# An attention pass that stores its running maxima to DRAM, in a four-layer graph network kernel

## The chip, the cores and the metric

The kernel runs on one core of one Trainium2 chip. The metric is the time of one execution on the device in microseconds (us). The median of three runs is shown, and beside it the time of the one execution that the profiler recorded.

## The reference, cut to what matters

The program applies four graph layers, one after the other, to 12,500 nodes of 64 features with 212,500 edges, which are sorted by destination. Only the last layer, an attention layer, is touched by the change:

```python
# _L3_gnn_ref, cut
w1, w2, w3 = features @ W1, features @ W2, features @ W3
logits = w1[target] - w2[source] + d          # d: a small MLP of the edge's three attributes
seg_max = jax.ops.segment_max(logits, target, num_segments=m)
e = jnp.exp(logits - seg_max[target])
denom = jax.ops.segment_sum(e, target, num_segments=m)
a = e / denom[target]
out = jax.ops.segment_sum(a * (w3[source] + d), target, num_segments=m)
```

## The kernel before, in words

The edge list is padded to 1,664 chunks of 128 edges and cut into two halves of 832 chunks. The attention pass works on both halves at once: rows 0 to 63 of a tile hold the 64 features for edges of the first half, rows 64 to 127 for edges of the second. A group `c` is eight chunks, four of each half, so it is one tile of 128 rows and 512 columns (`GCOLS`). There are 208 groups (`GROUPS`), in 104 loop turns (`TURNS`) of two; `h` is the parity of the group and picks one of two buffers.

For each group the maximum over the edges of one destination is a running maximum. VectorE scans the logits in order of the edges (L1474), and `mask` adds a large negative number where a new destination begins. The result is `mm[:, h, 1:GCOLS+1]`. The sums of the exponentials and of the weighted values are scans too (L1497, L1506), scaled by the exponential of the change of the maximum. The sums of a node are right at its last edge, so the rows of the two sums are turned back, edges to partitions, and a matmul with a one-hot of last edges (`ends`) collects them for the nodes (L1808), which VectorE adds to `agg` (L1156).

One destination, the border, can have edges in both halves. Its maximum at its last edge in the second half is needed after the pass, to join the two parts. Before the change it comes out of TensorE: the maxima of every group are transposed (`turn_maxima`, four transposes, L1860), ScalarE copies the half that belongs to the second half of the edges out of PSUM (`maxima_back`, L917), and four matmuls with one column of `star_sel` each add them up in one PSUM column (`star`, L1804). `star_sel` is one only at the border's last edge.

The order on each engine is written out by hand, and semaphores join the engines:

- TensorE, group `c`: `values(c)` (L1869, L1872), `turn_back(c-1)` (L1848, L1851), `logits(c+1)` (L1817, L1823, L1834), with `turn_maxima(c-1)` inside `logits`, between the gathered half and the `w1` half. Eight calls of `collect` for group `c-2`, each with its L1808 and every second one with its L1804, lie between these.
- VectorE, group `c`: the scan of the maximum (L1474), the two differences (L1478, L1481), the exponent (L1482), the one-hots `spread` of group `c+1` (L1442, twice), `ends` of group `c-1` (L1451, twice), the scans of the sums (L1497, L1506) and the product (L1500), with eight adds to `agg` (L1156) between them. Before L1474 it waits that the transposes of group `c-2` have read `mm` (`m_turned`).
- ScalarE, group `c`: the copy of eight columns of gather indices (L925), the copies of the turned sums of group `c-1` (L911, L913), two exponentials (L929, L931), and the copy of the turned maxima (L917). Only that last copy raises `rows_ready`, for which the collecting matmuls wait.
- GpSimd: eight gathers for each group (L650), which start when L925 has given the indices.
- SyncE (SP): twelve loads for each group, `attention_loads`: eight windows of `w1_table` (L594, 32 KB each), `dt_in` from `edge_d` (L595, 256 KB), `dst_ab` (L600, 512 KB) and `mask` (L603, twice 128 KB). The loads of group `c` start when `values(c-2)` is done (`values_ready`), and `logits(c)` and the one-hots of `c` wait for all twelve (`in3`).

Ahead of the pass VectorE prepares whole rows of destinations (L1414 to L1432) while SP already loads for groups 0 and 1. Behind it VectorE joins the two parts of the border (L1526 on).

Of the kernel before, what the change touches and what calls it, by code (L numbers as in the profile page):

```python
# [17 lines left out]
D = 64  # L18
P = 128
# [7 lines left out]
HALF = EDGES // 2  # L27
# [126 lines left out]
def build(nc, a):  # L154
# [3 lines left out]
    with ctx:  # L158
        def sb(name, shape, dt=F32):
            return ctx.enter_context(nc.sbuf_tensor(name, shape, dt))  # L160

        def sem(name):
            return ctx.enter_context(nc.semaphore(name))

        def dram(name, shape, dt=F32):
            return nc.dram_tensor(name, shape, dt).ap()
# [4 lines left out]
        edge_d = dram("edge_d", [P, HALF])  # L171
        mask_d = dram("mask_d", [2, HALF])
        x_d = dram("x_d", [NP, D])
        a_d = dram("a_d", [(ENTRIES + 1) * ENTRY])
# [31 lines left out]
        mlp_b = sb("mlp_b", [P, 2, 3])  # L206
        centred = sb("centred", [P, 2])
        small = sb("small", [P, 16])
        stats = sb("stats", [D, N_NODES // BN_CHUNK, 6])
# [52 lines left out]
        os_rows = [x.rearrange("p (j s w) -> p j s w", j=4, s=2) for x in (sflat[:, 0:GROUP * P], part(GROUP * P))]  # L262
        m_rows = [sflat[:, 1024 + 256 * x:1280 + 256 * x].rearrange("p (j w) -> p j w", j=4) for x in range(2)]
        assert at[0] <= NP, at[0]
# [45 lines left out]
        value = psum[:, 2, :]  # L310
        o_back, s_back, m_back = psum[:, 3, :], psum[:, 4, :], psum[:, 3, :]
        star = psum[0:D, 7, 0:1]
        dense = [psum[:, 2 + x, :] for x in range(2)]
# [78 lines left out]
        turned_back = sem("turned_back")  # L392
        o_copied = sem("o_copied")
        m_turned = sem("m_turned")
        rows_ready = sem("rows_ready")
# [32 lines left out]
        def _(sp):  # L428
# [155 lines left out]
            sp.wait_ge(reloaded, 64)  # L584

            def attention_loads(c, h):
                begin = nc.values_load_multi_w_load_instructions(
                    base[0:1, bass.ds(c * GROUP, GROUP)], engines=[mybir.EngineType.SP], min_val=0, max_val=N_NODES,
                    skip_runtime_bounds_check_because="destinations are nodes")[1]
                if not (isinstance(c, int) and c < 2):  # L590

                    sp.wait_ge(values_ready, c - 1)
                for k in range(GROUP):
                    sp.dma_start(w1_win[:, h * GROUP + k, :], w1_table[bass.ds(begin[k], P), :]).then_inc(in3[h], 16)  # L594
                sp.dma_start(dt_in[:, h, :], edge_d[:, bass.ds(c * GCOLS, GCOLS)]).then_inc(in3[h], 16)  # L595
                if not (isinstance(c, int) and c < 2):

                    sp.wait_ge(spread_ready, 2 * (c - 1))
                    sp.wait_ge(shift_ready, c - 1)
                sp.dma_start(dst_ab[:, h], a["dst_rows"][:, bass.ds(c * GCOLS + 1, GCOLS)].partition_broadcast(P))\  # L600
                    .then_inc(in3[h], 16)
                for s in range(2):
                    sp.dma_start(mask[s * D:(s + 1) * D, h, :],  # L603
                                 mask_d[s:s + 1, bass.ds(c * GCOLS, GCOLS)].partition_broadcast(D)
                                 .rearrange("p a c -> p (a c)")).then_inc(in3[h], 16)

            for t in turns(sp, TURNS):
                for h in range(2):
                    c = 2 * t + h
                    attention_loads(c, h)  # L610


            rows = a["out"][0:(STEPS - 1) * SC, :].rearrange("(i b p) d -> i p b d", b=SB, p=P)
# [101 lines left out]
        def _(act):  # L715
# [189 lines left out]
            def sums_back(c, x):  # L905

                act.wait_ge(turned_back, c + 1)
                if not (isinstance(c, int) and c < 2):

                    act.wait_ge(summed, PASS0(7) + (c - 1) * GROUP)  # L910
                act.copy(os_rows[x][:, :, :, 0:64], o_back.rearrange("p (j s w) -> p j s w", j=4, s=2))\  # L911
                    .then_inc(o_copied, 1)
                act.copy(os_rows[x][:, :, :, 64:128], s_back.rearrange("p (j s w) -> p j s w", j=4, s=2))  # L913

            def maxima_back(c, x):
                act.wait_ge(m_turned, c + 1)
                act.copy(m_rows[x], m_back.rearrange("p (j s w) -> p j s w", j=4, s=2)[:, :, 1, :])\  # L917
                    .then_inc(rows_ready, 1)

            for t in turns(act, TURNS):  # L920
                for h in range(2):
                    c = 2 * t + h

                    act.wait_ge(values_ready, c + 1)
                    act.copy(idx[:, 0, 8 * h:8 * h + 8], src_i[:, bass.ds((t + 1) * K + 8 * h, 8)]).then_inc(idx_ready, 1)  # L925
                    if not at_start(c):
                        sums_back(c - 1, 1 - h)
                    act.wait_ge(shift_ready, c + 1)
                    act.activation(rr, rr, ACT.Exp).then_inc(factor_ready, 1)  # L929
                    act.wait_ge(excess_ready, c + 1)  # L930
                    act.activation(pp, pp, ACT.Exp).then_inc(p_ready, 1)  # L931
                    if not at_start(c):
                        maxima_back(c - 1, 1 - h)
            sums_back(GROUPS - 1, 1)
            maxima_back(GROUPS - 1, 1)

# [7 lines left out]
        def _(dve):  # L944
# [463 lines left out]
            for h in range(2):  # L1408
# [12 lines left out]
            own.wait()  # L1421
            own.step(dve.tensor_scalar(star_sel, dst_i[:].rearrange("p (c s) -> p c s", s=2)[:, :, 1], border, None,
                                       ALU.is_equal))
            own.wait()
            link(dve.tensor_tensor(star_sel, star_sel, weight[:].rearrange("p (c s) -> p c s", s=2)[:, :, 1], ALU.mult))
            link(dve.scalar_tensor_tensor(pd, dst_i[:], iota_p[:], dst_l[:], ALU.add, ALU.subtract))
# [5 lines left out]
            dve.memset(ss[:, 1, GCOLS - 1:GCOLS], 0.0).then_inc(star_ready, 1)  # L1432
            dve.wait_ge(star_ready, 1)

            def spread_out(c, h, t, s):
# [18 lines left out]
            def attention_group(t, h):  # L1454
# [14 lines left out]
                if not (isinstance(c, int) and c < 2):  # L1469

                    dve.wait_ge(m_turned, c - 1)
                dve.wait_ge(in3[h], 16 * IN3 * (t + 1))
# [52 lines left out]

            dve.wait_ge(fix_pe, 1)  # L1526
            m_a, f_a, f_b = fix[0:D, 0:1], fix[0:D, 2:3], fix[0:D, 3:4]
# [3 lines left out]
            link(dve.scalar_tensor_tensor(m_a, mm[0:D, 1, GCOLS:GCOLS + 1], cut, hold, ALU.mult, ALU.add))  # L1531
            link(dve.tensor_copy(fix[0:D, 1:2], star))
            link(dve.tensor_tensor(fix[0:D, 6:7], m_a, fix[0:D, 1:2], ALU.max))
# [8 lines left out]
            dve.sem_inc(fix_dve, 1)  # L1542
            dve.wait_ge(fix_pe, 2)
            link(dve.tensor_copy(fix[:, 8:11], fix_ps[:, 0:3]))
# [9 lines left out]
        def _(pe):  # L1554
# [239 lines left out]
            pe.wait_ge(star_ready, 1)  # L1794
            pe.matmul(star, zeros_b[:, 0:64], zeros_b[:, 0:1], start=True, stop=False)

            def collect(c, x, k):
# [3 lines left out]
                if k == 0:  # L1801
                    pe.wait_ge(rows_ready, c + 1)
                if s == 1:
                    pe.matmul(star, m_rows[x][:, j, :], star_sel[:, bass.ds(c * 4 + j, 1)], start=False, stop=False)  # L1804
                if k % 4 == 0:
# [4 lines left out]

            def logits(c, t, h, between, halfway=None):

# [5 lines left out]
                for s in range(2):  # L1818
                    for j in range(4):
# [5 lines left out]
                        if j == 3:  # L1825
                            between()
                if halfway:
                    halfway()
                for s in range(2):
# [11 lines left out]
            def turn_back(c, h, between):  # L1841
# [11 lines left out]
                between()  # L1853

            def turn_maxima(c, h):

                pe.wait_ge(o_copied, c + 1)
                settle(pe)
                for j in range(4):
                    last = pe.transpose(m_back[:, j * P:(j + 1) * P], mm[:, h, 1 + j * P:1 + (j + 1) * P], ident[:])  # L1860
                last.then_inc(m_turned, 1)

# [16 lines left out]
            for t in turns(pe, TURNS, tail=1):  # L1879
                for h in range(2):  # L1880
# [12 lines left out]
                    if not (isinstance(c, int) and c == GROUPS - 1):  # L1893
                        logits(c + 1, t + h, 1 - h, between,
                               None if at_start(c) else lambda: turn_maxima(c - 1, 1 - h))
                    else:
                        turn_maxima(c - 1, 1 - h)
                    while not at_start(t) and collected[0] < GROUP:
# [3 lines left out]
            turn_back(GROUPS - 1, 1, lambda: None)  # L1902
            turn_maxima(GROUPS - 1, 1)
            for k in range(GROUP):
                collect(GROUPS - 1, 1, k)
            pe.matmul(star, zeros_b[:, 0:64], zeros_b[:, 0:1], start=False, stop=True).then_inc(fix_pe, 1)

            pe.wait_ge(fix_dve, 2)
# [55 lines left out]
```

## Time and profile before

| what | value |
|---|---|
| median of three runs | 16477.82 us (16471.98 to 16481.75) |
| the profiled execution, its own time | 16483.96 us |
| its span, first to last instruction | 16481.9 us |
| attention pass, logits of group 0 to the last add | about 13886.6 to 16410.8 us of the span |
| TensorE busy in the span | 12520.9 us (76%) |
| VectorE, ScalarE, GpSimd busy | 10474.9, 3016.0, 11388.8 us |

Busy time of TensorE is modelled: matmuls are pipelined, so 100% says that no gap was seen, not that each matmul is at its shortest. The start times of the matmuls and the chain of waits say how far apart they really are.

### The profile page before, as it was taken

The numbers are of one execution on the slowest core, as the hardware profiler recorded it, in microseconds if no ns is written. First come the engines' busy times: TensorE is split into PE (matmuls) and PEld (weight loads), VectorE is DVE, ScalarE is ACT, GpSimd is POOL, SyncE is SP. The second block draws the span as 40 slices with busy tenths as digits, with TensorE's granted clock in tenths as the row PEclk, the third lists the DMA queues.
The fourth block names the chain that finished last, engine by engine and source line by source line (L and its number), as shares of the span: only waits on it lengthen the run. The fifth ranks groups of instructions, "written<-read, shape, count | busy, mean of one in ns | idle before, by whom it ended". The sixth has DMA issues, their size and how long they took to land.

```text
span 16481.9 us, 281541 instructions
## 1 busy us (share of the span) xinstructions
PE 12520.9 (76%) x54826; PEld 6948.6 (42%) x54826; DVE 10474.9 (64%) x32727; ACT 3016.0 (18%) x4249; POOL 11388.8 (69%) x11204
## 2 busy tenths in 40 slices
PE   5666333336988888788888888888566667999998
PEld 3333222223333433444454445334222225777776
DVE  6666333335556555667767775666655556888888
ACT  0000000001000000133323332332222222222222
POOL 5777666666776677467767776777677774777775
PEclk9999999999998899799989997998555556999998
DMA  7811111114664566477767775666111113555564
GB/s 298 337 26 22 9 9 9 9 9 136 187 188 138 173 191 190 108 236 237 235 191 236 240 227 165 197 196 167 34 33 33 33 33 93 153 152 152 152 153 121
DMA packets 1508268, 2269.30 MB, mean 138 GB/s; under 512 B 728651, under 2 KB 932811, under 8 KB 1488940
## 3 DMA queue, kind: packets, MB, share of 16 engines
q1 hardware_dynamic: 1065744, 1740.76, 32.8%
q0 software_dynamic: 417280, 476.00, 14.7%
q10 hardware_dynamic: 24348, 42.84, 0.7%
q8 instruction: 289, 4.73, 0.1%
q14 instruction: 607, 4.97, 0.1%
HBM read 1926.62 MB, written 331.85 MB: 137 GB/s over the span
## 4 chain that ended last, share of the span: by engine, by line
PE 56%; DVE 16%; issue 14%; POOL 6%; DVEq 4%; DMA 4%; ACT 1%; POOLq 0%; SPq 0%; ACTq 0%
PE psum L1651 16%; PE psum L1635 13%; DVE wide L1232 7%; POOL ring L650 5%; PE psum L1808 4%; PE psum L1707 3%; PE psum L1710 3%; PE psum L1714 3%; PE psum L1834 3%; DVE ring L1142 3%; PE psum L1823 2%; DVEq L1159 2%; DVE agg L1156 2%; DMA ring<-table,idx 2%; PE psum L1595 2%
## 5 line engine op out<-in xcount | busy, mean ns | idle before, releaser
L650 POOL DMA_INDIRECT ring<-table,idx x10592 | 10479.0, 989 | 4042.0 <-issue 3052.8
L1635 PE MATMUL psum<-ring 128*64 128x128 f32 (+1 forms) x17856 | 4249.2, 346 | 3058.3 <-issue 1559.7
L1156 DVE TENSOR_TENSOR agg<-psum,agg 64x128 f32 (+1 forms) x10592 | 3000.5, 283 | 3356.9 <-PE psum L1635 2978.7
L1635 PEld LDWEIGHTS psum<-ring 128*64 128x64 f32 (+1 forms) x17856 | 2504.6, 181 | 5536.0 <-issue 4175.2
L1651 PE MATMUL psum<-xn_flat,stage 128*64 128x512 f32 (+3 forms) x8820 | 4066.7, 588 | 7.8 <-DMA xn_flat<-a_d 4.9
L1142 DVE TENSOR_SCALAR ring<-iota,dst_l,weight 128x128 f32<-128x128 f32 x7264 | 2570.1, 355 | 737.6 <-issue 514.6
L1651 PEld LDWEIGHTS psum<-xn_flat,stage 128*64 128x64 f32 (+1 forms) x8820 | 1321.8, 172 | 1347.5 <-issue 1303.0
L722 ACT COPY idx<-src_i 128x16 int32 (+1 forms) x558 | 112.8, 202 | 7098.0 <-PE psum L1635 7041.2
L1232 DVE RECIPROCAL wide<-wide 128x512 f32<-128x512 f32 x416 | 1389.9, 3341 | 0.6
L674 POOL DMA_INDIRECT a_d<-wide x544 | 857.8, 1577 | 536.6 <-DMA a_d<-wide 504.0
L1714 PE MATMUL psum<-hist_hi,stage 128*128 128x98 bf16 x3344 | 798.5, 243 | 408.6 <-DVE hist_hi L1281 395.4
L1312 DVE TENSOR_SCALAR wide<-psum,wide 128x128 f32<-128x128 f32 x544 | 190.4, 350 | 1228.0 <-PE psum L1731 1228.0
L1280 DVE TENSOR_SCALAR stage<-iota_b,hist_f 128x128 bf16<-128x128 bf16 x3344 | 880.9, 263 | 1.4
L1714 PEld LDWEIGHTS psum<-hist_hi,stage 128*128 128x128 bf16 x3344 | 329.7, 100 | 1279.2 <-DVE hist_hi L1281 824.0
L1281 DVE TENSOR_SCALAR hist_hi<-iota_b,hist_f 128x98 bf16<-128x98 bf16 x3344 | 859.2, 257 | 0.0
L804 ACT ACT_TABLE_LOAD x416 | 533.7, 1283 | 1068.9 <-DVE wide L1234 1064.9
L1710 PE MATMUL psum<-wide,blk 128*128 128x512 f32 x832 | 551.1, 749 | 42.3 <-ACT wide L794 36.3
L1707 PE MATMUL psum<-wide,mlp 6*128 6x512 f32 (+1 forms) x832 | 574.7, 778 | 2.9 <-ACT wide L804 1.3
L1142 DVE TENSOR_SCALAR ring<-iota,dst_l 128x128 f32<-128x128 f32 x1664 | 467.7, 281 | 143.5 <-PE psum L1635 134.5
L798 ACT ACT_TABLE_LOAD x415 | 532.4, 1283 | 9.3 <-issue 0.7
L804 ACT ACTIVATE wide<-wide,mlp_b 128x512 f32<-128x512 f32 x416 | 338.2, 813 | 989.1 <-DVE wide L1234 986.6
L1834 PE MATMUL psum<-wide 128*64 128x128 f32 x3328 | 495.6, 283 | 0.0
(249 smaller groups left out, 11880.5 us busy)
## 6 DMA issues: line engine op xcount, KB each, us to landing
xn_flat<-a_d SPq DMA_DIRECT2D x1960, 512.0 KB
a_d<-wide SPq DMA_DIRECT2D x9, 25088.0 KB, 175.7
ring<-table,idx POOLq DMA_INDIRECT x10592
wide<-in_dst_rows SPq DMA_DIRECT2D x208, 512.0 KB
stage<-table SPq DMA_DIRECT2D x490, 128.0 KB
wide<-w_table SPq DMA_DIRECT2D x1664, 32.0 KB
wide<-edge_d SPq DMA_DIRECT2D x208, 256.0 KB
wide<-mask_d SPq DMA_DIRECT2D x416, 128.0 KB
```

What stands on the lines that cost most here:

```text
L650: pool.indirect_dma_start(gathered[:, k, 0:PASS_WIDTH[q]], None, table, bass.IndirectOffsetOnAxis(ap=idx[:, x, k:k + 1], axis=0))\
L804: act.activation((e_z, e_out)[par], e_y, ACT.Gelu, bias=mlp_b[:, par, 2:3], scale=mlp_b[:, par, 1:2]).then_inc(e_act, 1)
L1142: dve.tensor_scalar(onehot[:, k % ONEHOTS, :], iota[:], dst_l[:, bass.ds(col, 1)], scale, ALU.is_equal, ALU.mult).then_inc(onehot_ready, 1)
L1156: dve.tensor_tensor(to, (window3[k % 2] if q == 7 else window[k % 4])[0:w], to, ALU.add).then_inc(added, 1)
L1232: own.step(dve.reciprocal(e_sd, e_sd))
L1280: dve.tensor_scalar(hist_lo[:, k % HIST_RING, :], iota_b[:], hist_f[:, 0, k:k + 1], None, ALU.is_equal)
L1635: pe.matmul(window[k % 4][0:w], gathered[:, k, 0:w], onehot[:, k % ONEHOTS, :], start=True, stop=True)\
L1651: last = pe.matmul(dense[x][0:w, 0:cols], t_ring(job % SLOTS, w)[:, j, :], a_ring[:, e % SLOTS, j, 0:cols], start=job == 0 and j == 0, sto ...
L1707: pe.matmul(e_prod, w, x, start=True, stop=True).then_inc(e_mm, 1)
L1710: pe.matmul(e_var, blk[:], e_sq, start=True, stop=True).then_inc(e_mm, 1)
L1714: pe.matmul(hist, hist_lo[:, k % HIST_RING, :], hist_hi[:, k % HIST_RING, :], start=False, stop=False)\
L1834: last = pe.matmul(to, w1_win[:, h * GROUP + k, :], spread[:, 4 * s + j, :], start=False, stop=k == GROUP - 1, skip_group_check=True)
```

## The change

The transposes of the maxima, their copy out of PSUM and the matmuls with `star_sel` are taken out. In their place ScalarE issues one DMA for each group, behind its second exponential, that stores the group's maxima (128 rows of 512 floats, 256 KB) to a new DRAM tensor `m_d`. VectorE's scan waits for the store of group `c-2` in place of the transposes. `rows_ready` is raised by the second of the two copies of the sums.

Which column of `m_d` is the border's is counted ahead of the pass: VectorE counts the edges of the second half that belong to the border, a one-column matmul adds the count over the partitions, VectorE subtracts one (`star_at`), and SP waits for that (`star_known`) before its first attention load. After all loads SP waits for all stores and fetches the one column of 64 floats into `star`.

```diff
@@ SyncE, ahead of the attention loads
             sp.wait_ge(reloaded, 64)
 
+            sp.wait_ge(star_known, 1)
@@ SyncE, after them
+            at = nc.values_load_multi_w_load_instructions(
+                star_at[0:1, 0:1], engines=[mybir.EngineType.SP], min_val=0, max_val=HALF - 1,
+                skip_runtime_bounds_check_because="an edge of the second half")[1][0]
+            for h in range(2):
+                sp.wait_ge(m_stored[h], 16 * TURNS)
+            sp.dma_start(star[:], m_d[D:P, bass.ds(at, 1)], allow_slow_non_contiguous=True).then_inc(star_loaded, 16)
@@ ScalarE, sums_back
-                act.copy(os_rows[x][:, :, :, 0:64], o_back.rearrange("p (j s w) -> p j s w", j=4, s=2))\
-                    .then_inc(o_copied, 1)
-                act.copy(os_rows[x][:, :, :, 64:128], s_back.rearrange("p (j s w) -> p j s w", j=4, s=2))
-
-            def maxima_back(c, x):
-                act.wait_ge(m_turned, c + 1)
-                act.copy(m_rows[x], m_back.rearrange("p (j s w) -> p j s w", j=4, s=2)[:, :, 1, :])\
+                act.copy(os_rows[x][:, :, :, 0:64], o_back.rearrange("p (j s w) -> p j s w", j=4, s=2))
+                act.copy(os_rows[x][:, :, :, 64:128], s_back.rearrange("p (j s w) -> p j s w", j=4, s=2))\
                     .then_inc(rows_ready, 1)
@@ ScalarE, the group
                     act.activation(pp, pp, ACT.Exp).then_inc(p_ready, 1)
-                    if not at_start(c):
-                        maxima_back(c - 1, 1 - h)
+                    act.dma_start(m_d[:, bass.ds(c * GCOLS, GCOLS)], mm[:, h, 1:GCOLS + 1]).then_inc(m_stored[h], 16)
@@ VectorE, ahead of the pass
+            count = small[:, 6:7]
+            link(dve.tensor_scalar(star_sel, dst_i[:].rearrange("p (c s) -> p c s", s=2)[:, :, 1], border, None,
+                                   ALU.is_equal))
+            link(dve.tensor_reduce(count, star_sel, AX.X, ALU.add))
+            dve.memset(small[:, 7:8], 1.0).then_inc(star_counted, 1)
...
             dve.wait_ge(star_ready, 1)
+            dve.wait_ge(star_counted, 2)
+            dve.tensor_scalar(star_at[:], star_count, -1.0, None, ALU.add).then_inc(star_known, 1)
@@ VectorE, the group
-                    dve.wait_ge(m_turned, c - 1)
+                    dve.wait_ge(m_stored[h], 16 * t)
@@ TensorE
+            pe.wait_ge(star_counted, 1)
+            pe.matmul(star_count, small[:, 6:7], small[:, 7:8], start=True, stop=True).then_inc(star_counted, 1)
...
-                if s == 1:
-                    pe.matmul(star, m_rows[x][:, j, :], star_sel[:, bass.ds(c * 4 + j, 1)], start=False, stop=False)
...
-                if halfway:
-                    halfway()
...
-            def turn_maxima(c, h):
-                pe.wait_ge(o_copied, c + 1)
-                settle(pe)
-                for j in range(4):
-                    last = pe.transpose(m_back[:, j * P:(j + 1) * P], mm[:, h, 1 + j * P:1 + (j + 1) * P], ident[:])
-                last.then_inc(m_turned, 1)
```

## Rows read from the trace of the kernel before

**Rows 1.** Busy time by stretch: PE, PEld, DVE, ACT, POOL, clock, DMA share, GB/s.

```profile
13920.00:14320.00 400.00, 400.00 (x2924) 292.70 (x2924) 344.76 (x665) 89.91 (x201) 291.43 (x265) 1.00 0.57 152
14320.00:16370.00 2050.00, 2050.00 (x14977) 1499.70 (x14974) 1768.85 (x3403) 457.70 (x1021) 1632.36 (x1363) 1.00 0.60 152
```

**Rows 2.** Chain of waits: its lines in 14000 to 16300, and single pieces.

```profile
by line: PE psum L1808 26.2%; PE psum L1834 18.1%; PE psum L1823 16.4%; PE psum L1872 9.7%; PE psum L1817 7.1%; PE psum L1869 7.1%; PE psum L1848 4.9%; PE psum L1851 3.6%; PE psum L1860 3.6%; PE psum L1804 3.2%
```

```profile
15003.08 0.20 PE psum L1804 x2
...
15004.56 1.02 PE psum L1823 x8
...
15007.43 0.44 PE psum L1860 x4
...
15016.61 1.02 PE psum L1823 x8
```

**Rows 3.** Who waited for whom in 14000 to 16300: total us, times, longest.

```profile
ACT idx L925 <- PE psum L1872: 1095.5, 191, 5.7
...
DVE agg L1156 <- PE psum L1808: 275.7, 478, 0.8
```

**Rows 4.** GpSimd's gathers in 13920 to 14290, then in 14320 to 16370.

```profile
L650 POOL DMA_INDIRECT ring<-table,idx x247 | 272.1, 1101 | 99.5 <-issue 66.1 <-ACT idx L925 33.4
```

```profile
L650 POOL DMA_INDIRECT ring<-table,idx x1363 | 1634.1, 1199 | 419.6 <-issue 393.7 <-ACT idx L925 25.9
```

**Rows 5.** Timeline of one group: gathers and the VectorE scans beside them.

```profile
15006.35 1.27 DVE L1497 TENSOR_TENSOR_SCAN wide<-wide 128x512 f32<-128x512 f32 x1
...
15006.45 1.92 POOL L650 DMA_INDIRECT ring<-table,idx  x1 [0.30 <-issue]
...
15011.19 1.28 DVE L1474 TENSOR_TENSOR_SCAN wide<-wide,psum 128x512 f32<-128x512 f32 x1
...
15011.55 0.94 POOL L650 DMA_INDIRECT ring<-table,idx  x1 [0.30 <-issue]
```

**Rows 6.** SP's DMA queue (packets, MB, share): 12016 to 12030, then 13920 to 16370.

```profile
q1 hardware_dynamic: 144, 0.26, 5.1%
...
edge_d<-wide SPq DMA_DIRECT2D x1, 256.0 KB
```

```profile
q1 hardware_dynamic: 351781, 266.67, 43.1%
```

**Rows 7.** Half microseconds when the loads have landed, early and late; columns of rows 1.

```profile
14121.00:14121.50 0.50, 0.50 (x11) 0.48 (x8) 0.50 (x3) 0.00 (x0) 0.20 (x2) 1.00 0.09 33
16206.00:16206.50 0.50, 0.50 (x9) 0.33 (x8) 0.50 (x3) 0.00 (x0) 0.36 (x1) 1.00 0.17 58
```

**Rows 8.** Timeline: TensorE's first use of those loads, early and late.

```profile
14124.13 1.02 PE L1817 MATMUL psum<-wide,ident 128*128 128x512 f32 x2
```

```profile
16208.20 1.02 PE L1817 MATMUL psum<-wide,ident 128*128 128x512 f32 x2
```

**Rows 9.** Timeline of the start of the attention pass.

```profile
13872.21 3.99 SPq L594 DMA_DIRECT2D wide<-w_table  x8
...
13886.33 0.06 DVE L1432 MEMSET wide<- 128x1 f32 x1
...
13886.65 2.07 PE L1817 MATMUL psum<-wide,ident 128*128 128x512 f32 x2
...
13895.29 3.98 SPq L594 DMA_DIRECT2D wide<-w_table  x8
...
13907.30 2.07 PE L1817 MATMUL psum<-wide,ident 128*128 128x512 f32 x2 [4.21 <-DMA wide<-mask_d]
```

**Rows 10.** Timeline of the end of the pass.

```profile
16390.06 0.63 ACT L931 ACTIVATE wide<-wide 128x512 f32<-128x512 f32 x1
...
16401.95 0.58 ACT L911 COPY wide<-psum 128x512 f32<-128x512 f32 x1 [11.01 <-PE psum L1851]
...
16404.23 0.79 PE L1808 MATMUL psum<-ring,wide 128*128 128x128 f32 x2 [0.46 <-ACT stage L917]
```

More of the change, by code:

```diff
@@ L172, in build @@
         mask_d = dram("mask_d", [2, HALF])
+        m_d = dram("m_d", [P, HALF])
         x_d = dram("x_d", [NP, D])
@@ L207, in build @@
         centred = sb("centred", [P, 2])
+        star = sb("star", [D, 1])
+        star_at = sb("star_at", [1, 1], I32)
         small = sb("small", [P, 16])
@@ L262, in build @@
         os_rows = [x.rearrange("p (j s w) -> p j s w", j=4, s=2) for x in (sflat[:, 0:GROUP * P], part(GROUP * P))]
-        m_rows = [sflat[:, 1024 + 256 * x:1280 + 256 * x].rearrange("p (j w) -> p j w", j=4) for x in range(2)]
         assert at[0] <= NP, at[0]
@@ L310, in build @@
         value = psum[:, 2, :]
-        o_back, s_back, m_back = psum[:, 3, :], psum[:, 4, :], psum[:, 3, :]
-        star = psum[0:D, 7, 0:1]
+        o_back, s_back = psum[:, 3, :], psum[:, 4, :]
+        star_count = psum[0:1, 7, 0:1]
         dense = [psum[:, 2 + x, :] for x in range(2)]
@@ L392, in build @@
         turned_back = sem("turned_back")
-        o_copied = sem("o_copied")
-        m_turned = sem("m_turned")
+        m_stored = [sem("m_stored0"), sem("m_stored1")]
+        star_counted = sem("star_counted")
+        star_known = sem("star_known")
+        star_loaded = sem("star_loaded")
         rows_ready = sem("rows_ready")
@@ L931, in _ @@
                     act.activation(pp, pp, ACT.Exp).then_inc(p_ready, 1)
-                    if not at_start(c):
-                        maxima_back(c - 1, 1 - h)
+                    act.dma_start(m_d[:, bass.ds(c * GCOLS, GCOLS)], mm[:, h, 1:GCOLS + 1]).then_inc(m_stored[h], 16)
             sums_back(GROUPS - 1, 1)
-            maxima_back(GROUPS - 1, 1)
             act.wait_ge(fix_dve, 1)
@@ L1421, in _ @@
             own.wait()
[L1422 to L1425, printed above, removed]
+            count = small[:, 6:7]
[3 more added lines that the diff above has]
+            dve.memset(small[:, 7:8], 1.0).then_inc(star_counted, 1)
             link(dve.scalar_tensor_tensor(pd, dst_i[:], iota_p[:], dst_l[:], ALU.add, ALU.subtract))
@@ L1522, in _ @@
             dve.wait_ge(scans_done, GROUPS)
-            dve.wait_ge(fix_pe, 1)
+            dve.wait_ge(star_loaded, 16)
             m_a, f_a, f_b = fix[0:D, 0:1], fix[0:D, 2:3], fix[0:D, 3:4]
@@ L1531, in _ @@
             link(dve.scalar_tensor_tensor(m_a, mm[0:D, 1, GCOLS:GCOLS + 1], cut, hold, ALU.mult, ALU.add))
-            link(dve.tensor_copy(fix[0:D, 1:2], star))
+            link(dve.tensor_copy(fix[0:D, 1:2], star[:]))
             link(dve.tensor_tensor(fix[0:D, 6:7], m_a, fix[0:D, 1:2], ALU.max))
@@ L1542, in _ @@
             dve.sem_inc(fix_dve, 1)
-            dve.wait_ge(fix_pe, 2)
+            dve.wait_ge(fix_pe, 1)
             link(dve.tensor_copy(fix[:, 8:11], fix_ps[:, 0:3]))
@@ L1794, in _ @@
             pe.wait_ge(star_ready, 1)
-            pe.matmul(star, zeros_b[:, 0:64], zeros_b[:, 0:1], start=True, stop=False)
+            pe.wait_ge(star_counted, 1)
+            pe.matmul(star_count, small[:, 6:7], small[:, 7:8], start=True, stop=True).then_inc(star_counted, 1)
             def collect(c, x, k):
@@ L1809, in collect, with logits @@
                     .then_inc(summed, 1)
-            def logits(c, t, h, between, halfway=None):
+            def logits(c, t, h, between):
                 pe.wait_ge(in3[h], 16 * IN3 * (t + 1))
@@ L1893, in _ @@
                     if not (isinstance(c, int) and c == GROUPS - 1):
[L1894 to L1897, printed above, removed]
+                        logits(c + 1, t + h, 1 - h, between)
                     while not at_start(t) and collected[0] < GROUP:
@@ L1902, in _ @@
             turn_back(GROUPS - 1, 1, lambda: None)
-            turn_maxima(GROUPS - 1, 1)
             for k in range(GROUP):
                 collect(GROUPS - 1, 1, k)
-            pe.matmul(star, zeros_b[:, 0:64], zeros_b[:, 0:1], start=False, stop=True).then_inc(fix_pe, 1)
             pe.wait_ge(fix_dve, 2)
```

## The prediction, made before the changed kernel was run

> **What bounds the kernel now.** I read four views, in this order.
>
> The busy time by stretch comes first [rows 1]. The change touches only the attention pass. From 13920 to 16370 TensorE is busy all the time at a granted clock of 1.00, VectorE for 86% and ScalarE for 22%. A busy TensorE is modelled, so this alone proves nothing.
>
> The chain of waits comes second [rows 2]. In the pass it names TensorE's lines and nothing else. The same matmuls come back after 16.61 - 4.56 = 12.05 us, which is the period of a group. L1860, the transposes of the maxima, holds 3.6% of it, which is 0.43 us, and the single piece shows 0.44. L1804, the star matmuls, hold 3.2%, which is 0.39 us: one of the four calls in a group costs 0.20, the one behind the transposes L1851, and the rest is about 0.06 each.
>
> Third, who waits for whom [rows 3]. ScalarE idles 5.7 us of each period at L925. VectorE waits 275.7 / 191 = 1.44 us in each group for collecting matmuls of TensorE. So both follow TensorE. VectorE's own work is 344.76 / 400 x 12.05 = 10.4 us [rows 1].
>
> Fourth, GpSimd, the engine that could be a hidden bound [rows 4]. Its 8 gathers with the gaps called issue take (272.1 + 66.1) / 30.9 groups = 10.95 us in the early stretch, and it waits another 1.1 us for its indices. In the late stretch they take (1634.1 + 393.7) / 170.4 = 11.90 us, and hardly a wait is left. Yet TensorE runs the same number of instructions in a microsecond in both, 7.31 [rows 1]. So the gathers don't set the period: with 1.1 us to spare it is no shorter. TensorE's own instructions set it.
>
> **The change part by part.**
>
> *Taken from TensorE.* Each group loses L1860 (0.44) and four L1804 (0.39), 0.83 in all by the chain. The matmuls with 64 output rows can overlap a small neighbour, so some of the 0.06 pieces may give nothing back. If only the 0.20 and the transposes count it is 0.64. I take 0.78, near the chain's value, as the chain is made of start times. Over 206 groups: 206 x 0.78 = 161 us, with bounds 132 and 171. The period would be 11.27 us.
>
> *Do the others follow to 11.27?* VectorE's 10.4 us fit, and its 1.44 us of waiting shrink to about 0.7. The waits are at adds that follow collecting matmuls, which themselves come earlier. It stays close behind TensorE but not ahead of it.
>
> *Taken from ScalarE:* the copy L917, which nothing but the collecting matmuls two groups later waited for. Nothing in the steady state is gained. *Added to it:* one DMA issue for a group behind L931. No ScalarE issue is in the trace of this pass. Nothing behind it in the queue is due before the next L925, for which ScalarE idles 5.7 us, so anything from 0.3 to 2 us is covered, and I cost it at nothing.
>
> *VectorE's new wait.* L1474 of group c waits for the store of group c-2. That store is issued about 6 us into its own group, so it has some 17 us at the new period before it is awaited. The queue behind that wait would be all of VectorE's group, and TensorE behind it. It would need a landing of over 17 us, while the twelve loads of a group, with their issue, take 12 [rows 9]. Nothing.
>
> *The store's traffic.* This is the price that isn't plain. The nearest row is the store of the same size from the edge stage [rows 6]: SP's queue took 5.1% of 14 us, so 0.71 us on each of the 16 engines, for a store of 256 KB and few other packets. The upper bound is the pass itself: 43.1% of 2450 us over 204 groups is 5.2 us for the 1280 KB that SP loads in a group, so 256 KB at that rate cost 1.04 us. The store starts just as SP's big loads (edge_d, dst_rows, masks) do.
>
> What do these loads hide behind? In the late stretch the DMA engines go quiet at about 16206.5 [rows 7] and TensorE needs the data at 16208.20 [rows 8], so 1.7 us are left. In the early stretch it is 14124.13 - 14121.5 = 2.6 us. Between the start of a group's loads (end of `values`) and their use lie one whole period and the part up to L1817, so 0.78 + 0.20 = 0.98 us of it goes away. Late, 0.72 us are left, and a store at 0.71 to 1.04 us takes all of it or 0.3 us too much; early 1.6 us are left and nothing happens. A wait in one group gives the next group's loads more time, so about half of an excess is paid. For some 150 late groups: 0 to 0.16 us each, 0 to 24 us. The engines also have the same gathers in less time, so I double the upper end to 50 and take 20 us.
>
> The Trainium skill (DMA: Bandwidth & Descriptors, section "Issuing engines are not separate DMA queues") says that DMAs started by any engine run on the same 16 DMA engines and interleave, so that issuing from ScalarE saves only sequencer time. That speaks against counting the store as free because it has a queue of its own. By that rule the loads are pushed out by the store's share, as reckoned above; if the queue were separate the 20 us would be 0.
>
> *GpSimd's port.* A gather issued within L1497, a scan that reads two SBUF tiles, takes 1.92 us; one within L1474, which reads PSUM for one of its inputs, takes 0.94 [rows 5]. So how long eight gathers take hangs on where they fall between VectorE's instructions, and that explains 10.95 early and 11.90 late. The Trainium skill (GPSIMD Engine Reference, section 1, Specifications) says that its SBUF interfaces are shared with VectorE, with contention from instructions with two SBUF inputs, and the trace agrees. If the gathers stay at 11.90 they would bound the period (a rival below). With a wait for the indices in each group they start afresh at the same place, as in the early stretch, and need 10.95, less than 11.27.
>
> *The start of the pass.* Here the change costs time. SP now waits for `star_known` before its first load. Before, its loads for group 0 started at 13872.21, beside VectorE's preparation, which ends at 13886.33; TensorE started at 13886.65 [rows 9]. Now they start only after that preparation (the row sum in place of the product on the same 832 columns is taken as equal), the counting matmul, the subtraction and SP's register read, some 1.5 us: 13887.9. From first load to the use of the last one it takes 13907.30 - 13895.29 = 12.0 us in the same rows. That makes 13899.9, 13.3 us later. With the gathers of the first turn nearly done it may be quicker, down to 9 us, so 10.3 to 13.3; I take 12. The loads of group 1 follow 7 us behind and group 2's start with `values(0)`, both as before, so nothing of it is won back.
>
> *The end.* The last group's L1860 and L917 go: L911 starts at 16401.95 and the first collecting matmul at 16404.23 [rows 10], of which the two copies need about 1.1, so 1.1 to 1.2 us are won; with the last L1804 about 2 us. The column fetch is covered: the last store is issued behind L931 at 16390.06, and store and fetch have 20 us until VectorE asks.
>
> **The sum.** The profiled execution took 16483.96. It is -161 (TensorE), +20 (loads late), +12 (start), -2 (end): 16353. The median of the runs is 6 us under the profiled one, so **16347 us**, 0.8% less.
>
> **The rivals.**
>
> 1. *The loads become the bound* more than reckoned. For: late slack of only 0.72 us, and engines near 60% busy on average. Against: the price from the edge stage just fits. If the store pushes the landing out by 2 us, the excess is 1.3, half of it for 150 groups is 98 us, and the time is about 16425.
> 2. *GpSimd becomes the bound.* For: 11.90 us in the late stretch. Against: 10.95 where it starts from the indices. If it stays at 11.90, the late 170 groups gain 0.15 each (26) and the early 36 gain 0.78 (28): 16478 - 54 + 10 = about 16434.
> 3. *It doesn't do what it says*: the modelled busy time hides another wait of TensorE and the period stays at 12.05. Then only the start shows: about 16488. Against: start times, not ends, give the pieces of the chain.
> 4. *Slower:* the stores push the landings of `attention_loads` beyond what TensorE can wait. Net 151 us must be eaten (161 less 10), which is 0.73 in each of 206 groups, at half the excess 1.46, so the store must delay the landing by more than 0.72 + 1.46 = 2.2 us, three times its 0.71. At 3 us it is about 16478 + 10 - 161 + 206 x 1.14 = 16562.
>
> **How the numbers follow.** Forecast 0.62, with its own range 16316 (171 us gained, no wait for loads, start 10) to 16408 (132 gained, 50 of waits, start 13); rival 1 0.17; rival 2 0.12; rival 3 0.04; rival 4 0.05. The range 16316 to 16440 takes in the first three. A change of 0.2% (33 us) is about what this measurement can tell from none. Faster by more than that: 0.91, within it 0.05, slower 0.04.
>
> **What would show it.** Right: no L1860 or L1804, period 11.2 to 11.4 between the same matmuls, TensorE still 100% busy, VectorE's waits for L1808 under 0.8 us a group, ScalarE's idle at L925 near 5 us, pass starting about 12 us later. Wrong: idle of L1817 released by a load or of L1823 by a gather, gathers at 11.9 us a group with no wait for L925, L1474 released by the store. The forecast fails if the landings after 14300 are pushed out by well over 1 us.

## The result and the profile after

The changed kernel takes 16292.64 us, median of four runs (16284.83 to 16298.64), against 16475.82 for the kernel before (the median of four runs; the table above has three of them). The ratio is 0.9888, 95% interval 0.9871 to 0.9905. That is 183 us less, where 131 were forecast. The time lies outside the stated range, whose lower end was 16316. On another chip the same kernel gave 0.9893 (0.9876 to 0.9909).

The profiled execution took 16287.49 us, 196.5 less than that of before. Not all of it belongs to the change. VectorE's preparation of the attention pass (the subtraction on 128 x 1664) starts at 13857.0 and in the kernel before at 13875.4, and all up to there is untouched. From that instruction to the end it is 2428.7 us now and 2606.5 before, so 177.8 us less. This stretch of one profile is the sharper measure, and I use it below as "pass and tail".

Busy time by stretch, as in [rows 1]:

```profile
13920.00:14320.00 400.00, 399.93 (x2742) 279.94 (x2738) 372.23 (x722) 83.43 (x180) 310.86 (x290) 1.00 0.70 189
14320.00:16170.00 1850.00, 1847.58 (x12608) 1292.60 (x12607) 1716.09 (x3319) 384.69 (x830) 1396.42 (x1329) 1.00 0.72 188
```

TensorE is still the busy one, VectorE is at 93% (before 86%), and the DMA share went from 0.60 to 0.72. The chain of waits of the kernel after, from one group's first matmul of the logits (L1825) to the next group's, with the middle left out:

```profile
15000.14 0.86 PE psum L1825 x2
15001.00 1.02 PE psum L1831 x8
...
15010.35 0.22 PE psum L1816 x2
15010.57 0.44 PE psum L1857 x4
15011.01 0.22 PE psum L1816 x2
15011.23 0.86 PE psum L1825 x2
```

The group's period is 15011.23 - 15000.14 = 11.09 us; it was 12.05 [rows 2]. L1816 is the collecting matmul, L1808 before. The place to look at is behind the transposes L1857. In the kernel before the same place, with a star matmul in between, read so (its chain of waits, one piece of it is in [rows 2]):

```profile
15001.83 0.59 PE psum L1848 x4
15002.42 0.22 PE psum L1808 x2
15002.64 0.44 PE psum L1851 x4
15003.08 0.20 PE psum L1804 x2
15003.28 0.42 PE psum L1808 x2
```

So 0.62 us behind the transposes became 0.22. The star matmul's own 0.20 went, and the collecting matmul behind it fell from 0.42 to 0.22. The same lines show such a step for the transposes: four of them took 0.59 us behind a matmul of 64 columns (L1872, just ahead of L1848) and 0.44 behind a collecting matmul.

Who waits for whom from 13920 to 16170 (total us, times, longest), as in [rows 3]:

```profile
ACT idx L933 <- PE psum L1870: 1574.7, 202, 8.7
...
DVE agg L1162 <- PE psum L1816: 93.9, 194, 0.9
...
PEld psum L1825 <- DMA wide<-mask_d: 5.9, 19, 0.9
```

VectorE's wait for collecting matmuls fell from 1.44 to 93.9 / 202 = 0.46 us a group. TensorE now waits for a group's loads 19 times, 5.9 us in all; the same view of the kernel before has no such wait. GpSimd's gathers, early and late as in [rows 4]:

```profile
L663 POOL DMA_INDIRECT ring<-table,idx x268 | 288.1, 1075 | 82.6 <-issue 76.8 <-ACT idx L933 5.8
```

```profile
L663 POOL DMA_INDIRECT ring<-table,idx x1329 | 1397.3, 1051 | 453.9 <-issue 373.2 <-ACT idx L933 80.6
```

The busy time with the gaps called issue is, early, (288.1 + 76.8) / 33.5 = 10.9 us for a group's gathers; late it is (1397.3 + 373.2) / 166.1 = 10.7, against 11.9 late before. The start of the pass, as in [rows 9]:

```profile
13868.55 0.15 DVE L1442 TENSOR_SCALAR star_at<-psum 1x1 int32<-1x1 f32 x1 [0.56 <-PE psum L1805]
...
13869.74 3.99 SPq L600 DMA_DIRECT2D wide<-w_table  x8
...
13880.86 2.08 PE L1825 MATMUL psum<-wide,ident 128*128 128x512 f32 x2 [12.42 <-DMA wide<-mask_d]
```

The first load is issued 1.8 us after VectorE's last memset (13867.93), and TensorE starts 11.1 us after that load. The first scan of the pass comes 29.4 us after the preparation's start, before the change 17.7: 11.7 us lost.

The sum for pass and tail: start +11.7, 206 groups x (11.093 - 12.047) = -196.5, late loads +10 (mean period 11.142 against the median 11.093), end -3.4 (from the last scan of the maximum to the end of the kernel 94.0 us, before 97.4). That is -178.

### The profile page after: what moved, and what is told of

It is laid out like the page before. It is cut to its first block, busy times and chain, and to the rows that moved or that the text cites. A ratio compares the mean times of both kernels' runs of the same rounds, so it can differ in the third digit from the quotient of the medians.

```text
span 16285.7 us, 275945 instructions
## 1 busy us (share of the span) xinstructions
PE 12312.4 (76%) x52330; PEld 6720.4 (41%) x52330; DVE 10467.2 (64%) x32729; ACT 2938.4 (18%) x4041; POOL 11182.0 (69%) x11204
## 4 chain that ended last, share of the span: by engine, by line
PE 55%; DVE 16%; issue 14%; POOL 5%; DVEq 4%; DMA 4%; ACT 1%; SPq 1%; POOLq 0%; ACTq 0%
PE psum L1660 16%; PE psum L1644 14%; DVE wide L1238 7%; POOL ring L663 5%; PE psum L1816 4%; PE psum L1716 3%; PE psum L1719 3%; PE psum L1723 3%; DVE ring L1148 3%; PE psum L1840 3%; PE psum L1831 2%; DVEq L1165 2%; DVE agg L1162 2%; DMA ring<-table,idx 2%; PE psum L1604 2%
## 5 line engine op out<-in xcount | busy, mean ns | idle before, releaser
L663 POOL DMA_INDIRECT ring<-table,idx x10592 | 10272.3, 970 | 4063.5 <-issue 3039.2
L1840 PE MATMUL psum<-wide 128*64 128x128 f32 x3328 | 494.7, 282 | 0.0
```

The source lines that it names most:

```text
L663: pool.indirect_dma_start(gathered[:, k, 0:PASS_WIDTH[q]], None, table, bass.IndirectOffsetOnAxis(ap=idx[:, x, k:k + 1], axis=0))\
L1840: last = pe.matmul(to, w1_win[:, h * GROUP + k, :], spread[:, 4 * s + j, :], start=False, stop=k == GROUP - 1, skip_group_check=True)
```

## The experiments

All are told by their ratio to the kernel before on the same chip, and by pass and tail of their profile, which leaves the scatter of the earlier stages out. The first two kernels leave the border's maximum incomplete, and the third leaves out the transposes that it is made from.

**One star matmul out.**

```diff
-                if s == 1:
+                if s == 1 and k != 3:
                     pe.matmul(star, m_rows[x][:, j, :], star_sel[:, bass.ds(c * 4 + j, 1)], start=False, stop=False)
```

> The kernel before without one of the four star matmuls of a group, the one behind the transposes L1851 (the border's maximum is then incomplete). Theory A, my reading of the changed kernel's chain: that matmul also takes away the cheap place behind the transposes, where a collecting matmul costs 0.22 us and not 0.42, so it costs 0.20 + 0.20 = 0.40 us a group and the kernel gains 206 x 0.40 = 82 us (period 11.65). Rival B, the sum of the prediction: it costs its own piece of the chain, 0.20, so 41 us (period 11.85).

Ratio 0.9948 (0.9935 to 0.9962), 86 us; pass and tail 2524.9, 82 less than before. The period is 11.645, so 0.40 us less, and the chain shows theory A as it stands:

```profile
15000.08 0.22 PE psum L1808 x2
15000.30 0.44 PE psum L1851 x4
15000.74 0.22 PE psum L1808 x2
15000.96 0.86 PE psum L1817 x2
```

**The other three out** (`if k == 3` in the same place).

> The kernel before without the other three star matmuls of a group (the border's maximum is then incomplete). Theory A: each costs 0.06 us or less, since it overlaps its neighbours, so 0.12 to 0.18 a group and 25 to 37 us. Rival: the price of all four is spread evenly over them, then three quarters of 0.39 to 0.50, so 60 to 77 us.

Ratio 0.9983 (0.9974 to 0.9992), 28 us; pass and tail 2579.6, 27 less; period 11.928, 0.12 less for all three. Theory A. Two of them gave back their 0.06 us each. The one in the middle of the 64-column matmuls gave nothing back: eight L1823 took 1.02 us around it and take 1.02 without it. The kernel before, and this run:

```profile
15006.00 0.64 PE psum L1823 x5
15006.64 0.06 PE psum L1804
15006.70 0.32 PE psum L1823 x3
```

```profile
15010.20 1.02 PE psum L1823 x8
```

**The transposes out.**

```diff
-                for j in range(4):
-                    last = pe.transpose(m_back[:, j * P:(j + 1) * P], mm[:, h, 1 + j * P:1 + (j + 1) * P], ident[:])
-                last.then_inc(m_turned, 1)
+                pe.sem_inc(m_turned, 1)
```

> The kernel before without the four transposes of the maxima; ScalarE's copy and the star matmuls stay, so they add up other numbers. Theory A and the prediction: 0.44 us a group, 91 us (period 11.61). Rival: the copies and waits around them held TensorE up too, then more than 110 us.

Ratio 0.9948 (0.9934 to 0.9961), 86 us; pass and tail 2513.9, 93 less; period 11.607, 0.44 less, as forecast. The three add up: 0.40 + 0.12 + 0.44 = 0.96, against 0.954 for the whole change.

**The new tensors declared and not used**, in the kernel before.

> The kernel before with the three new tensors (m_d in DRAM, star and star_at in SBUF) declared and unused, nothing else changed. The changed kernel's profile reaches the attention pass 18 us earlier than the one of before, in stages that the change does not touch. Theory A: that is scatter between executions, so the time is that of before within 5 us and the start of the pass moves by some us either way. Rival: other addresses make the earlier stages faster, then 10 to 18 us faster.

Ratio 1.0003 (0.9994 to 1.0012): nothing. Its profile still reaches the preparation at 13853.5, 22 us before that of the kernel before, with the same program up to there. So an early start by the 18 us of the changed kernel's profile is no more than the scatter of the stages ahead; 21 runs of the kernel before on this chip go from 16466.5 to 16511.5. Its pass and tail is 2602.6, where the kernel before, the same work on another chip, has 2606.5: differences of 4 us in pass and tail say nothing.

**The changed kernel again, as a base on the chip of the next three.**

> The changed kernel itself, beside the three below on one chip. 183 us under the kernel before, as measured already; the interval then was 156 to 213.

Ratio 0.9893 (0.9876 to 0.9909), pass and tail 2429.3, which repeats 2428.7.

**No store.**

```diff
-                    act.dma_start(m_d[:, bass.ds(c * GCOLS, GCOLS)], mm[:, h, 1:GCOLS + 1]).then_inc(m_stored[h], 16)
+                    act.sem_inc(m_stored[h], 16)
```

> The changed kernel without its store in each group; ScalarE raises the semaphore itself and the one column is fetched from edge_d, so the border is joined with a wrong maximum. Theory A: the store's traffic costs only where loads land late, about 0.05 us a group in the changed kernel (period 11.14 by its scans against 11.09 for TensorE's work), so 5 to 12 us faster than the changed kernel. Rival, the prediction: it costs 20 us or more of late loads.

Ratio 0.9889 (0.9872 to 0.9905), pass and tail 2431.3: 2 us more than with the store, so no difference. The waits for loads are there without it too:

```profile
PEld psum L1825 <- DMA wide<-mask_d: 7.5, 20, 0.7
```

Both theories miss. The store costs nothing that can be seen. The loads are late in a few groups without it too, so it is not the store that makes them late. The kernel before, at 12.05 us a group, has no such wait, which points to the shorter period; no run tests that by itself.

**Two stores** (a second `dma_start` to a tensor `m2_d`, both waited for).

> The changed kernel with each store issued twice, to two tensors, so 512 KB a group are written. Theory A, from the prediction's slack: the loads land another 0.7 us later, the slack of the late groups (about 0.7 us before the store) is then overdrawn by about 0.7, of which half is paid: 0.3 to 0.4 us in most of 206 groups, 40 to 80 us slower than the changed kernel, with TensorE waiting for the loads at L1825. Rival: the DMA engines at 71% take it in their gaps, then under 15 us.

Ratio 0.9895 (0.9878 to 0.9911), pass and tail 2434.5: 5 us more than with one. ScalarE's queue then holds 12.9% of the DMA engines:

```profile
q10 hardware_dynamic: 57312, 104.36, 12.9%
```

That is about 1.4 us an engine and group for 512 KB, so the price of the bytes was right (0.71 for one). What they push out is not: the rival's number holds. That the engines take the bytes in their gaps fits their mean share of 0.72 in the changed kernel, and is a reading, not a test.

**The wait for star_known behind the loads.**

```diff
-            sp.wait_ge(star_known, 1)
             def attention_loads(c, h):
...
+            sp.wait_ge(star_known, 1)
             at = nc.values_load_multi_w_load_instructions(
```

> The changed kernel with SP's wait for star_known moved behind the attention loads, ahead of the register read, so the first loads run beside VectorE's preparation again. Theory A: the start costs 12 us in the changed kernel (TensorE's first logits came 12.8 us after the preparation's last operation, before 0.3), all of it comes back: 11 to 13 us faster than the changed kernel. Rival: the first groups wait for something else and less than 5 us come back.

Ratio 0.9892 (0.9875 to 0.9908), no different in whole runs. In the profile the first scan comes 17.5 us after the preparation's start, 29.2 in its base, and pass and tail is 2417.9, 11.4 us less. In the profile the start's price is as theory A says. Whole runs don't show it: the medians are 16273.33 and 16273.74, and the scatter of the stages ahead is larger than 11 us.

**Both collecting matmuls of turn_back behind the second transposes.**

```diff
                     pe.transpose(o_back[:, j * P:(j + 1) * P], oo[:, h, j * P:(j + 1) * P], ident[:])
-                between()
                 for j in range(4):
...
                 last.then_inc(turned_back, 1)
                 between()
+                between()
```

> The changed kernel with the two collecting matmuls of turn_back issued together behind the second set of transposes, in place of one behind each set. Theory A: a collecting matmul costs 0.22 us only right behind a set of transposes and 0.42 elsewhere, so one of the two now costs 0.42: 206 x 0.20 = 41 us slower than the changed kernel (period 11.29). Rival: what made them cheap is the loads or waits around turn_back, not the neighbour, then no difference, within 8 us.

Its six executions fall into two sets, 16270.67 to 16284.51 and 16362.68 to 16386.93, and the profiled one is of the second. Its period is 11.70, TensorE waits for gathers 356 times in 190 groups, and GpSimd hardly waits for indices, 28.6 us in all (lines in 13920 to 16150 and 13920 to 16120):

```profile
PEld psum L1831 <- DMA ring<-table,idx: 124.6, 356, 0.7
```

```profile
L663 POOL DMA_INDIRECT ring<-table,idx x1504 | 1742.5, 1159 | 459.0 <-issue 430.4 <-ACT idx L933 28.6
```

(1742.5 + 430.4) / 188 = 11.6 us for eight gathers. So the profiled execution is what rival 2 of the prediction describes. Two more of the six are as slow, but no profile shows what held them up. The fast three are at 0.9897 of the kernel before, the changed kernel at 0.9888 to 0.9893; that is the rival's number, no difference, though not for its reason, as the run with seven gathers below shows.

**Four collecting matmuls among the transposes.**

```diff
                     pe.transpose(o_back[:, j * P:(j + 1) * P], oo[:, h, j * P:(j + 1) * P], ident[:])
-                between()
+                    if j % 2 == 1:
+                        between()
```

(and the same for the second set)

> The changed kernel with four collecting matmuls in turn_back, one behind each pair of transposes, and one less in each of the later places. Theory A: all four are then cheap, two more than in the changed kernel, so 2 x 0.20 us a group less; TensorE would need 10.69 us, close to VectorE's 10.4 to 10.6, so 50 to 82 us faster than the changed kernel. Rival 1: the cheap place needs four transposes before it, or TensorE now waits for VectorE's adds, then within 15 us of it. Rival 2: the loads, which already land late in some late groups, take half of it back, then 25 to 45 us faster.

Ratio 0.9967 (0.9956 to 0.9979), some 120 us slower than the changed kernel; pass and tail 2552.9 against 2428.7; mean period 11.74. All three cases were wrong. The chain from 15000 to 15024 is GpSimd alone:

```profile
by line: POOL ring L663 76.4%; issue 24.9%; POOLq L109 0.4%; POOLq L721 0.1%; POOLq L422 0.1%
```

**The same with the loads first.**

> The kernel of e10 with SP's wait for star_known moved behind the loads as in e8. From the start of VectorE's preparation to the end 11 us less than e10, and if e10 is faster than the changed kernel, the fastest of all; in whole runs 11 us drown in the scatter of the stages ahead.

Ratio 0.9967 (0.9955 to 0.9978). Pass and tail 2540.3 against 2552.9, so the start gave its 12 us; the rest is as slow as e10.

**Seven gathers a group**, to take work off GpSimd, in the changed kernel, in e9 and in e10. The kernels leave out the eighth gather, so its chunk's values are wrong, and its bytes are gone from the DMA engines too; the runs don't part the two:

```diff
-                                gather(7, 0, g * GROUP + k)
+                                if k < GROUP - 1:
+                                    gather(7, 0, g * GROUP + k)
...
-                        pe.wait_ge(gathered_s[h * GROUP + k], 16 * (TURN0(7) + t + 1))
+                        if k < GROUP - 1:
+                            pe.wait_ge(gathered_s[h * GROUP + k], 16 * (TURN0(7) + t + 1))
```

> The changed kernel with seven gathers a group in the attention pass in place of eight; the eighth chunk reads what lies in its buffer, so its values are wrong. It is the base for e13 and e14. Theory A: TensorE sets the changed kernel's period of 11.09, not GpSimd, so no difference to the changed kernel beyond 12 us. Rival: the gathers' landing holds it up here too, then more than 20 us faster.

Ratio 0.9894 (0.9877 to 0.9910), pass and tail 2430.3, period 11.092: no difference. The gathers don't hold the changed kernel up.

> e9 (both collecting matmuls behind the second set of transposes) with seven gathers a group. Theory A: e9's profile was at 11.70 only because GpSimd fell into a pattern of 11.7 us for its eight gathers; with seven it is as fast as e12, within 8 us, as both collecting matmuls cost 0.22 there (neither stands behind a matmul of 64 columns). Rival: the order itself makes TensorE slower, then 40 us or more slower than e12.

Ratio 0.9897 (0.9880 to 0.9913), pass and tail 2432.4, as fast as e12, and all four executions lie within 17 us, so the two speeds of e9 did not show in them. The chain shows two cheap collecting matmuls in a row:

```profile
15007.10 0.59 PE psum L1856 x4
15007.68 0.44 PE psum L1858 x4
15008.12 0.45 PE psum L1817 x4
15008.57 0.86 PE psum L1826 x2
```

So the theory A of e9, cheap only right behind transposes, falls: the second stands behind another collecting matmul and costs 0.22 too.

> e10 (four collecting matmuls among the transposes) with seven gathers a group. Theory A: GpSimd was e10's bound too (its gathers fill its whole profile at 11.8 us a group); with seven TensorE's saving shows, and it is 40 to 100 us faster than e12. Rival: waits for VectorE's adds and one-hots take it all, then it is no faster than e12.

Ratio 0.9884 (0.9868 to 0.9901), pass and tail 2408.2, 22 us under e12; e10 with eight gathers is at 2552.9. The gathers were e10's bound, as theory A says, but the saving is half of its lower end. At a mean period of 11.04 TensorE is busy for 1706 of 1780 us, and waits for VectorE's adds and, from 15000 to 15024, for a group's masks:

```profile
PEld psum L1817 <- DVE agg L1163: 214.9, 591, 1.4
```

```profile
15004.47 6.45 DMA wide<-mask_d
```

TensorE waits for a gather only twice, but GpSimd has no room here either:

```profile
L663 POOL DMA_INDIRECT ring<-table,idx x1365 | 1679.6, 1230 | 472.3 <-issue 443.9 <-ACT idx L934 28.4
```

The same view of e12:

```profile
L663 POOL DMA_INDIRECT ring<-table,idx x1351 | 1366.0, 1011 | 784.1 <-ACT idx L934 413.9 <-issue 370.2
```

The seven gathers take (1679.6 + 443.9) / 195 = 10.9 us a group here, and (1366.0 + 370.2) / 193 = 9.0 in e12. So this order makes each gather slower as well.

Of the kernels with all their gathers and the store, none is surely faster than the changed kernel in whole runs. Within pass and tail e8 is, by 11 us.

## Why the prediction was wrong, by its own steps

- **What bounds the kernel:** right. TensorE set the period; e1 to e3 took 0.40, 0.12 and 0.44 us out of its chain, and the period fell by just that.
- **Taken from TensorE:** this is the step that failed. The transposes gave their 0.44. The star matmuls were sized at 0.34 of 0.39 and gave 0.52. The term read the chain's share of L1804 and shaded it down for overlap. What it left out is what a removed matmul does to its neighbour: without the one behind L1851, the collecting matmul after it costs 0.22 and not 0.42. The row that shows it, 0.22 for the L1808 behind L1848, stood in the chain of the kernel before. Over 206 groups the term should have been 197 and not 161 us. This alone makes the forecast 36 us too high and is enough for the miss: the range's lower end took no more than 0.83 us a group, 171 us, and with 197 it would be 16290, under the measured 16292.64.
- **The store's traffic:** the second step that failed, worth 10 us. The store's own share was right: its queue held 6.6% of 2250 us over 202 groups, 0.73 us on each engine, against 0.71 from the edge stage. But it was added in full to the landing of SP's loads, and e6 and e7 show that none and two stores differ by 3 us, which is within the scatter of the measure. The late loads that do occur cost about 10 us, not 20, and are there without the store. That 10 is not far from the forecast's 20 is luck, as it is not the store's price.

```profile
q10 hardware_dynamic: 29088, 52.97, 6.6%
```

- The Trainium skill (DMA: Bandwidth & Descriptors, section "Issuing engines are not separate DMA queues") has DMAs interleave on the same 16 engines whatever engine starts them. The profile counts the store's queue on these engines, 6.6% of their time, and the delay that the prediction drew from the rule did not come; the measurement decides for no cost. The runs can't tell shared engines with room from separate ones.
- **ScalarE's issue and VectorE's new wait:** nothing, as said. The sign that the prediction named for it is wrong: ScalarE's idle before L933 did not fall to 5 us but rose to 7.8 a group. The copy L917 stood ahead of it and is gone.
- **GpSimd:** right for this kernel, with a margin of 0.2 to 0.4 us a group: the gathers went to 10.7 to 10.9 us in a period of 11.09. The reason given, where a gather falls beside VectorE, is borne out. From 14320 on, in the kernel before, one gather of each group starts within the scan L1497 and takes 1.91 us on average, and one within the scan L1506 and takes 1.32. In the kernel after the same two scans, now L1506 and L1515, give 1.35 and 0.94. That is 0.94 of the 1.24 us by which a group's gathers became shorter. The kernel after, one group:

```profile
15002.79 1.27 DVE L1506 TENSOR_TENSOR_SCAN wide<-wide 128x512 f32<-128x512 f32 x1
...
15003.32 1.49 POOL L663 DMA_INDIRECT ring<-table,idx  x1 [0.30 <-issue]
...
15005.21 1.28 DVE L1515 TENSOR_TENSOR_SCAN wide<-wide 128x512 f32<-128x512 f32 x1
...
15006.37 0.94 POOL L663 DMA_INDIRECT ring<-table,idx  x1 [0.30 <-issue]
```

- **Start and end:** +11.7 for +12, -3.4 for -2.
- **Rivals:** 1, 3 and 4 did not come. Rival 2 is absent here and real one edit away: in e10, and in the profiled execution of e9.
- Of the 52 us that were gained beyond the forecast (183 against 131), 36 are the TensorE term, 10 the loads and 1 the end with the start. The other 5 are the size of the scatter of the stages ahead, and I put them down to it without having shown it.

## What to carry to other kernels

Price a removed matmul by the start times of its neighbours, with and without such a matmul between them, and not by its own piece of the chain; the kernel before often shows both. A transfer added to DMA engines that were 60% busy did not delay the others here; price such a one from zero to its full length. When the bounding engine is relieved, look at what the next one does when its order against a third engine shifts: here a mere reordering of TensorE's matmuls cost about 100 us through GpSimd.

## What the runs showed of the hardware

A float32 matmul of 128 columns against a 128-column tile took 0.22 us of the chain behind transposes or behind another such matmul, and 0.42 behind one whose weights have 64 columns (L1831, L1840, L1870, L1804). The other side of the step costs too: the star matmul, of 64 columns, took 0.20 behind transposes and 0.06 behind other matmuls of 64 columns, and four transposes took 0.59 behind 64 columns and 0.44 behind 128. The runs show this in the kernels before and after, e1 and e13; why is open.

How long eight gathers take depends on where they fall between VectorE's instructions: 10.7 to 11.9 us in these kernels. A gather that starts within the scan L1483, which reads one of its inputs from PSUM, takes 0.94 us; one that starts within a scan with both inputs in SBUF took up to 1.9. The same program e9 ran at two speeds some 90 us apart, at a granted clock of 0.892 to 0.894 in all its executions, and with seven gathers it didn't in four. That the phase of the gathers makes its two speeds is not shown, as only a slow execution was profiled.

ScalarE's DMA issue ran ahead of an exponential that stands before it in the program, in all 208 groups, by 1.26 us in the median. The semaphores that both wait for had been raised by then:

```profile
16195.84 0.34 ACTq L940 DMA_DIRECT2D m_d<-wide  x1
...
16197.10 0.63 ACT L939 ACTIVATE wide<-wide 128x512 f32<-128x512 f32 x1
```
